# Local attention layers: another order of each engine's sections, units up to four steps apart, one probability eviction moved to VectorE

**Profile.** How to read it: one execution, slowest core, us unless ns; L and a number is a source line. 1 busy time by engine, 2 the same in 40 slices (tenths; PEclk the granted TensorE clock), 3 DMA queues, 4 the chain that set the end, 5 groups by cost and what they waited for, 6 DMA issues and landing times. The chain is left out here.

```text
span 1187.5 us, 17856 instructions; the slowest of 8 cores (1174.4 to 1187.5 us)
## 1 busy us (share of the span) xinstructions
PE 939.1 (79%) x6166; PEld 736.7 (62%) x6166; DVE 820.1 (69%) x2321; ACT 628.8 (53%) x1189; POOL 321.0 (27%) x297
## 2 busy tenths in 40 slices
PE   2784799999999999999387577787787736867775
PEld 2573588888888888888265255555555625534554
DVE  4777688988889898897585466655656535646653
ACT  3223577777767777776331355655646521115653
POOL 2800212121212121200230355435345201115440
PEclk9897899999999999999698699898989866768986
DMA  4003544435252525330730000000000010000000
GB/s 109 1 5 87 133 116 102 110 102 119 66 125 61 125 60 124 87 88 1 222 82 1 10 19 19 10 20 10 19 19 10 19 30 1 1 9 10 20 17 9
DMA packets 46364, 64.69 MB, mean 54 GB/s; under 512 B 17157, under 2 KB 26930, under 8 KB 46130
## 3 DMA queue, kind: packets, MB, share of 16 engines
q1 hardware_dynamic: 46274, 63.54, 22.1%
HBM read 32.18 MB, written 0.33 MB: 27 GB/s over the span
## 5 line engine op out<-in xcount | busy, mean ns | idle before, releaser
L1653 DVE TENSOR_TENSOR pTl<-Tp,pTh 128x512 fp32r<-128x512 f32 x256 | 164.3, 683 | 35.8 <-ACT pTh L1588 34.6
L1588 ACT CAST pTh<-Tp 128x512 fp32r<-128x512 f32 x256 | 137.8, 589 | 78.4 <-PE Tp L1517 78.4
L1599 ACT ACTIVATE y<-y,low 128x1024 f32<-128x1024 f32 x128 | 148.6, 1161 | 30.1 <-DVE low L1673 30.1
L1673 DVE CUSTOM_DVE_ANT_0 y<-S,bias 128x1024 f32<-128x1024 f32 x128 | 155.6, 1219 | 0.9 <-issue 0.9
L1517 PE MATMUL Tp<-ident,y 128*128 128x128 f32 x1024 | 134.8, 274 | 1.6 <-DVE pTl L1653 0.9
L1517 PEld LDWEIGHTS Tp<-ident,y 128*128 128x128 f32 x1024 | 116.8, 140 | 20.3 <-issue 6.3
L1493 PE MATMUL S<-packed 128*128 128x512 f32 x256 | 110.1, 430 | 9.7 <-DMA packed<-parts 9.7
L1494 PE MATMUL S<-packed 128*128 128x512 f32 x256 | 101.8, 398 | 0.0
L1531 PE MATMUL O<-pTh,V 128*128 128x512 f32 x256 | 100.8, 394 | 0.8 <-ACT oT L1579 0.8
L1531 PE MATMUL O<-pTl,V 128*128 128x512 f32 x256 | 99.9, 390 | 0.0
L803 POOL TENSOR_TENSOR rb<-ra,rb 128x512 f32<-128x512 f32 x44 | 55.9, 1271 | 132.7 <-DVE rb L839 132.7
(11 more groups left out here) (288 smaller groups left out, 2139.3 us busy)
## 6 DMA issues: line engine op xcount, KB each, us to landing
bias<-penalty SPq DMA_DIRECT2D x16, 960.0 KB, 6.0
packed<-parts SPq DMA_DIRECT2D x32, 384.0 KB, 4.2
packed<-parts SPq DMA_DIRECT2D x96, 128.0 KB, 4.1
VA<-V SPq DMA_DIRECT2D x44, 130.0 KB, 2.3
w<-in_L_attn_w SPq DMA_DIRECT2D x8, 320.0 KB, 3.5
pick<-in_c_pick SPq DMA_DIRECT2D x1, 1536.0 KB
wqkv<-in_L_ffn_wqkv SPq DMA_DIRECT2D x2, 768.0 KB
wg_raw<-in_L_ffn_Wg SPq DMA_DIRECT2D x2, 512.0 KB, 4.3
```

The lines of the kernel that those rows point to most:

```text
L1588: nc.scalar.copy(pTh[g % 2][:, j * NT // 2:(j + 1) * NT // 2, tok], Tp[:, j, :].rearrange("p (k n) -> p k n", n=P)).then_inc(p_hi, 1)
L1599: nc.scalar.activation(y[:, u % 3, :], y[:, u % 3, :], ACT.Exp, bias=low[:, u % 4:u % 4 + 1], scale=-1.0, accum_out=total[:, u:u + 1]).the ...
L1653: nc.vector.tensor_tensor(pTl[g % 2][:, ks, tok], Tp[:, j, :].rearrange("p (k n) -> p k n", n=P), pTh[g % 2][:, ks, tok].bitcast(f32), ALU ...
L1673: nc.vector.tensor_tensor_reduce(out=y[:, u % 3, :], in0=Sp[n % 2][:, :], in1=bias[:, h % 2, first - S + 1:first + 1][:, ::-1], scale=1.0, ...
```

**Timings so far.**

| | before |
|---|---|
| median of 3 runs | 1201.89 us (1195.7 to 1254.77) |
| the profiled execution's own time | 1189.25 us |
| its span, slowest core | 1187.5 us |
| spans of the 8 cores | 1174.4 to 1187.5 us |
| granted clock, per core | 0.893 to 0.898 |
| PE busy | 939.1 us (79%) |
| DVE busy | 820.1 us (69%) |
| ACT busy | 628.8 us (53%) |
| POOL busy | 321.0 us (27%) |

**Reference program.**

```python
def _layer(x, wqkv, qs, ksc, wo, lg, lb, w1, b1, w2, b2):   # twice (DEPTH = 2)
    h = shift_token(x)                      # half of the columns from the token before
    q, k, v = jnp.split(h @ wqkv, 3, axis=-1)          # 128 -> 3 x 512, 8 heads of 64
    q = l2norm(q) * qs
    k = l2norm(k) * ksc
    q, k = rotary_xpos(q, k)
    o = local_attention(q, k, v)            # windows of 64, each sees itself and the one before
    x = x + o @ wo
    h = shift_token(x)
    h = layernorm(h) * lg + lb
    a, g = jnp.split(h @ w1 + b1, 2, axis=-1)          # 128 -> 2 x 341
    return x + (a * gelu(g)) @ w2 + b2
```

**Patch.** The body of a step now asks for a unit by its lag: `unit(1)` is the unit of the step before, and the loop has NU + 4 steps. Each engine gets another order of its sections, with lags from 0 to 4. The eviction of the second group's transposed probabilities goes from ScalarE to VectorE, and one semaphore, `pT_ready`, takes the place of two. `transpose_o` is split by group, `gate` is split from `up`, and `up` waits also for `hT_ready` of the unit after next. The transfers of SyncE stay the same. The bodies of the other sections stay the same, and no instruction is added or dropped.

```diff
     def steps(body):
-        unit = lambda n: n if 0 <= n < NU else None
-        for i in range(NU + 2):
-            body(unit(i), unit(i - 1), unit(i - 2))
+        for i in range(NU + 4):
+            body(lambda lag: i - lag if 0 <= i - lag < NU else None)
+    def on_unit(n, section, *args):
+        if n is not None:
+            section(n, *args)
...
             def values(n, g_):
                 if g_ == 0:
                     pe.wait_ge(va_in, 32 * (n + 1))
-                    pe.wait_ge(pTa_ready, n + 1)
-                else:
-                    pe.wait_ge(pTb_ready, n + 1)
+                pe.wait_ge(pT_ready, HG * n + g_ + 1)
                 for h in heads_of(g_):
                     for b, v in ((0, VA[:, n % 3, h, :]), (1, V[:, n % 2, h, :])):
                         last = nc.tensor.matmul(A[g_][b * WIN:(b + 1) * WIN, 0, (h % HH) * (D1 + 1):(h % HH + 1) * (D1 + 1)],
                                                 pT[g_][:, h % HH, b * WIN:(b + 1) * WIN], v, start=True, stop=True)
                 last.then_inc(o_psum, 1)
-            def transpose_o(n):
-                for g_ in range(HG):
-                    pe.wait_ge(on_ready, HG * n + g_ + 1)
-                    for k in range(HG * g_, HG * g_ + HG):
-                        last = nc.tensor.transpose(A[0][:, 1, k * P:(k + 1) * P], on[:, k * P:(k + 1) * P], ident[:, :])
-                last.then_inc(oT_psum, 1)
+            def transpose_o(n, g_):
+                pe.wait_ge(on_ready, HG * n + g_ + 1)
+                for k in range(HG * g_, HG * g_ + HG):
+                    last = nc.tensor.transpose(A[0][:, 1, k * P:(k + 1) * P], on[:, k * P:(k + 1) * P], ident[:, :])
+                if g_ == HG - 1:
+                    last.then_inc(oT_psum, 1)
...
-            def up(n):
+            def gate(n):
                 l = layer(n)
                 pe.wait_ge(h2T_ready, n + 1)
                 for k, (r, m) in enumerate(HIDC):
                     last = nc.tensor.matmul(M[0:m, k * P:(k + 1) * P], LW[l]["w1"][:, HID + r:HID + r + m], h2T[:, :], start=True, stop=True)
                 last.then_inc(gate_psum, 1)
+            def up(n):
+                l = layer(n)
                 pe.wait_ge(v_ready, min(n + 2, NU))
+                pe.wait_ge(hT_ready, min(n + 3, NU))
...
-            def step(a_, b_, c_):
-                if c_ is not None:
-                    shift_in(c_)
-                if b_ is not None:
-                    scores(b_, 0)
-                if a_ is not None:
-                    transpose_in(a_)
-                if b_ is not None:
-                    scores(b_, 1)
-                if a_ is not None:
-                    project_k(a_)
-                if c_ is not None:
-                    transpose_ff(c_)
-                if a_ is not None:
-                    project_q(a_)
-                if b_ is not None:
-                    transpose_p(b_, 0)
-                if c_ is not None:
-                    up(c_)
-                if b_ is not None:
-                    transpose_p(b_, 1)
-                    values(b_, 0)
-                    values(b_, 1)
-                if c_ is not None:
-                    down(c_)
-                if a_ is not None:
-                    project_v(a_)
-                if b_ is not None:
-                    transpose_o(b_)
-                if a_ is not None:
-                    transpose_k(a_)
-                if b_ is not None:
-                    out(b_)
-                if a_ is not None:
-                    transpose_q(a_)
+            def step(unit):
+                on_unit(unit(1), project_q)
+                on_unit(unit(2), values, 0)
+                on_unit(unit(3), gate)
+                on_unit(unit(2), transpose_p, 1)
+                on_unit(unit(3), up)
+                on_unit(unit(2), transpose_o, 0)
+                on_unit(unit(2), values, 1)
+                on_unit(unit(3), down)
+                on_unit(unit(1), project_v)
+                on_unit(unit(1), transpose_k)
+                on_unit(unit(2), transpose_o, 1)
+                on_unit(unit(0), transpose_in)
+                on_unit(unit(1), transpose_q)
+                on_unit(unit(2), out)
+                on_unit(unit(1), scores, 0)
+                on_unit(unit(1), scores, 1)
+                on_unit(unit(2), shift_in)
+                on_unit(unit(0), project_k)
+                on_unit(unit(1), transpose_p, 0)
+                on_unit(unit(2), transpose_ff)
             steps(step)
...
-            def copy_p(n):
-                act.wait_ge(pT_psum, HG * n + 2)
-                nc.scalar.copy(pT[1][:, :, :].rearrange("p (k j) n -> p j k n", j=2),
-                               A[1][:, :, HALF:].rearrange("p j (k n) -> p j k n", n=P)).then_inc(pTb_ready, 1)
...
-            def step(a_, b_, c_):
-                if a_ is not None:
-                    copy_h(a_)
-                if b_ is not None:
-                    exp(b_, 0)
-                if c_ is not None:
-                    copy_h2(c_)
-                if a_ is not None:
-                    square(a_, 1, k_psum, sqk_ready)
-                if b_ is not None:
-                    exp(b_, 1)
-                if a_ is not None:
-                    square(a_, 0, q_psum, sqq_ready)
-                if b_ is not None:
-                    copy_p(b_)
-                if c_ is not None:
-                    gelu(c_)
-                if b_ is not None:
-                    copy_o(b_)
-                if a_ is not None:
-                    copy_v(a_)
-                    copy_q(a_)
+            def step(unit):
+                on_unit(unit(4), gelu)
+                on_unit(unit(2), square, 0, q_psum, sqq_ready)
+                on_unit(unit(2), copy_v)
+                on_unit(unit(3), copy_o)
+                on_unit(unit(2), copy_q)
+                on_unit(unit(1), copy_h)
+                on_unit(unit(2), exp, 0)
+                on_unit(unit(1), square, 1, k_psum, sqk_ready)
+                on_unit(unit(2), exp, 1)
+                on_unit(unit(3), copy_h2)
             steps(step)
...
-            def step(a_, b_, c_):
-                if c_ is not None:
-                    inverse_deviation(c_)
-                if a_ is not None:
-                    add(a_, 1, abk_ready, rotk_sum)
-                    inverse_norm(a_, 1, ssk_ready, rnk_ready)
-                    scale_k(a_)
-                    add(a_, 0, abq_ready, rotq_ready)
-                    inverse_norm(a_, 0, ssq_ready, rnq_ready)
+            def step(unit):
+                on_unit(unit(1), add, 0, abq_ready, rotq_ready)
+                on_unit(unit(1), inverse_norm, 0, ssq_ready, rnq_ready)
+                on_unit(unit(2), inverse_deviation)
+                on_unit(unit(0), inverse_norm, 1, ssk_ready, rnk_ready)
+                on_unit(unit(0), add, 1, abk_ready, rotk_sum)
+                on_unit(unit(0), scale_k)
             steps(step)
...
+            def copy_p(n, g_):
+                dve.wait_ge(pT_psum, HG * n + g_ + 1)
+                nc.vector.tensor_copy(pT[g_][:, :, :].rearrange("p (k j) n -> p j k n", j=2),
+                     A[g_][:, :, HALF:].rearrange("p j (k n) -> p j k n", n=P)).then_inc(pT_ready, 1)
...
-            def step(a_, b_, c_):
-                if c_ is not None:
-                    statistics(c_)
-                if b_ is not None:
-                    soften(b_, 0)
-                if c_ is not None:
-                    norm_ff(c_)
-                if b_ is not None:
-                    soften(b_, 1)
-                    copy_p(b_)
-                if a_ is not None:
-                    rotate(a_, 1, sqk_ready, abk_ready)
-                    sum_squares(a_, 1, sqk_ready, ssk_ready)
-                if b_ is not None:
-                    normalise(b_, 0)
-                if a_ is not None:
-                    rotate(a_, 0, sqq_ready, abq_ready)
-                if b_ is not None:
-                    normalise(b_, 1)
-                if c_ is not None:
-                    gated(c_)
-                if a_ is not None:
-                    sum_squares(a_, 0, sqq_ready, ssq_ready)
-                if c_ is not None:
-                    residual_ff(c_)
-                if a_ is not None:
-                    copy_k(a_)
-                if b_ is not None:
-                    residual(b_)
+            def step(unit):
+                on_unit(unit(2), rotate, 0, sqq_ready, abq_ready)
+                on_unit(unit(3), normalise, 1)
+                on_unit(unit(4), residual_ff)
+                on_unit(unit(2), sum_squares, 0, sqq_ready, ssq_ready)
+                on_unit(unit(2), copy_k)
+                on_unit(unit(3), residual)
+                on_unit(unit(2), soften, 0)
+                on_unit(unit(3), statistics)
+                on_unit(unit(2), soften, 1)
+                on_unit(unit(3), norm_ff)
+                on_unit(unit(1), sum_squares, 1, sqk_ready, ssk_ready)
```

(47 more changed lines are left out.)

**Predicted.** It took the order on the engines as the bound, no engine being full. Savings of 44 us in the first stage and 3 to 5 in the second, put at about 46, gave 1201.9 - 46 = 1156 us, range 1124 to 1192.

**Outcome.** The edit saved 7.5% of the run time.

The kernel after takes 1109.53 us (median of 4 runs, 1096.4 to 1117.66); before, measured beside it, took 1198.8 us. The ratio is 0.925, with a 95% interval of 0.912 to 0.938: 7.5% less.

The account below looks back on a forecast made before the run.

Parts of the forecast that it names:

- 44 predicted: First local-attention stage, 16 units: about 17.5 steps, each 15.2 us instead of 17.7, give 44 us.
- no engine is full and that the order sets the pace: Local attention: TensorE busy 13.7 us of a 17.7 us step, VectorE 10.4, ScalarE 10.2, GpSimd 7.4.
- TensorE's wait for the gated product: TensorE's wait for uT, 2.5 us per step, gets filled with a transposition and a value product and is gone.
- the one for the exponentials: TensorE's wait for the exponentials, 1.2 us per step, stays, as the query chain and both ScalarE table loads stay.
- TensorE's busy time, 13.7 us of a step: First local-attention stage: TensorE busy 69.53 us in 90 us, so 13.7 us of a 17.7 us step.
- a step of 15.2 us: First local-attention stage: the step falls from 17.7 to 15.2 us, the wait for uT gone, with some handoff loss.
- 3 to 5 us for the second call: Second local-attention stage, 6 units, 7.5 steps: would give 19 us, but only 3 to 5 counted.
- fill, drain and the layer boundary: Fill and drain stay alike; with the three-tile layer boundary they take most of the second stage's 19 us.
- moving the eviction: One 128x512 eviction of about 0.7 us goes from ScalarE to VectorE, which has room; no work is added.
- Its way to the other side: Query chain outgrows TensorE's work: step 18.5 us, 0.8 more over 25 steps, 1222 us; slower by over 2%: 0.07.

**Why the prediction was wrong.**

The main cause of the measured outcome: each turn of the loop, a step, has every engine work on several tiles that are in different stages. In before, one step was one ring: ScalarE's exponentials, TensorE's value products, VectorE's normalisation and gated product, then TensorE's row of sections from the down product to the scores, behind which the next exponentials could start. The new order gives the value products of a tile to the next step, so they are out of the ring and run beside the rest. It takes a step at full clock from 16.83 to 13.49 us, 50 us in the 15 step intervals of the first call of the local attention and 14 us in the second. With the new order but the value products put back into the step of their scores, the step was 17.43 us and the kernel took 1218.56 us, 1.028 of before. That shows that this part of the order is needed for the gain; the other parts, such as the later feed-forward, were not taken out one by one.

The second cause is TensorE's clock: before, it fell to 0.50 behind a wait of 2.6 us in 8 of the 15 intervals of the first call (core 6), which cost 16 us there, and after it stayed at 1.00. With that wait of before filled with idle transpositions and nothing else changed the kernel took 1160.29 us instead of 1186.44, 0.979 of before.

The prediction said faster and was right in that, but it gave 46 us where 89 were measured, and the time lies below its range of 1124 to 1192 us. On core 6 it missed 29 us in the first call (44 predicted, 72.9 measured) and 14 to 16 in the second (3 to 5 predicted, 18.6 measured).

- It said that no engine is full and that the order sets the pace. Right. The busiest engine of after still has 1.5 us idle in a step of 13.49.
- It said that TensorE's wait for the gated product, 2.5 us per step, would go, and the one for the exponentials, 1.2 us, would stay. Right in size: 0.3 and 1.0 us are left. Its reason for the second was that both table loads of ScalarE stay. They do, but the load ahead of the exponentials had held them up in before, by 0.96 us (they start at 726.83 us as the load ends, their bias was ready at 725.87), and in after it ends 0.4 us ahead of the bias.
- It took TensorE's busy time, 13.7 us of a step, as fixed work, took only the 2.5 us off a mean step of 17.7 us, and so came to a step of 15.2 us. This is the step that failed. The 13.7 us were a mean over steps of two kinds, 12.53 us of busy time at full clock and 15.26 where the clock fell, and the falls hung on the very wait that the prediction took away. In after TensorE is busy 11.95 us of 13.49. Its share should have been read from a step at full clock, and the wait's cost counted twice: once as time and once as lost clock. With 12.5 in place of 13.7 us, the same sum gives 14.0 us. The last 0.5 us is TensorE's busy time again, 12.5 before and 11.95 after for the same work. In part its sections overlap more: the 32 score matmuls take 1.12 us in one row, where two halves of 16 took 0.67 us each. The rest stays open.
- It counted 3 to 5 us for the second call, with six units, since fill, drain and the layer boundary would eat the gain. This term failed too. Measured: 18.6 us. The steps across the layer boundary are as short as the others, 13.5 us, so five intervals gave 13.9 us; fill and drain shrank too, by 4.7 us there and 6.6 us in the first call, where the prediction had taken them as alike. Its total is also off by a slip: 44 and 3 to 5 make 47 to 49 us, not 46.
- It said that moving the eviction costs nothing on the path. Right: the move alone left the kernel at 0.999 of before, and with the new order and the eviction back on ScalarE a step took 13.62 us instead of 13.49.
- Its way to the other side was a query chain that becomes longer than TensorE's work. Such a chain did become the limit: the ring after the change goes through gelu, the gated product, the transposition of q and the scores, with TensorE idle 1.5 us per step, and two more clips on GpSimd in a branch 0.16 us shorter lengthened the step by 0.47 us. But that chain closes at 13.49 us, not at 18.5.

**What to carry to other kernels.**

When several units are in flight and no engine is full, look for the ring: start at one instruction, follow what released it until the same instruction of the next unit, and see which sections are in it only by their place in an engine's order. Here giving a stage to the next step took it out of the ring (3.34 us per step), while one section moved within a step gave 0.94 us and left TensorE another wait. Take TensorE's busy time from a stretch at full clock, since a wait that you remove may also give the clock back: here it was 12.53 us there, and 13.7 us as a mean.

**What the runs showed of the hardware.**

- Work added to TensorE made a kernel faster: 14 idle transpositions per step in the wait for uT, ratio 0.979, with the granted clock of the stretch at 0.98 where before had 0.91.
- In after, a wait of 1.0 us for the exponentials and other gaps, 1.5 us in all per step, did not bring the clock down in 13 steps. The falls of before came behind the 2.6 us wait, in 8 of 15 intervals. With the transposition of the outputs moved into that wait, TensorE waited 1.4 us, worked 0.4 us and waited 0.3 us, and the clock still fell to 0.50 behind it, in 9 of the last 13 steps of the first call.
- In the profiled execution of after, core 1 had a granted clock of 0.81 in every 1.2 us stretch from 710 to 740 us, which is neither of the two levels, and steps of 14.68 us instead of 13.49; core 0 had such steps too. Over 680 to 880 us cores 0 and 1 had 0.89 and cores 2 and 3 of the same die 1.00. The Trainium skill, page "TensorE: Matmul & The Clock Gate", section "Seeing it yourself", tells of a peak-current limiter that takes a whole die to 13/16 of the clock, 0.8125. The level agrees; here two cores of a die ran at it and two did not, and the measurement decides.
- Between the h2 copy, which ends at 844.28 us, and gelu at 845.60 us stands nothing but the table load of 1.28 us. The Trainium skill, page "ScalarE: Activation LUTs", section "What ACT_TABLE_LOAD costs", gives about 1283 ns for the load, which agrees, and with a drain of about 1380 ns some 2.66 us for every switch to another table set. Here the whole switch takes 1.32 us, from 844.28 to 845.60, and the measurement decides.
